# Attention on eight cores: dividing by the softmax sums straight from PSUM

### What does this kernel compute?

```python
scores = jnp.einsum('bkgsd,bktd->bkgst', qg, k) * scale
scores = jnp.where(causal[None, None, None], -jnp.inf, scores)
p = jax.nn.softmax(scores, axis=-1)
out = jnp.einsum('bkgst,bktd->bkgsd', p, v)
out = out.reshape(b, N_HEADS, s, D_HEAD).transpose(0, 2, 1, 3).reshape(b, s, D_MODEL)
return bitlinear(out, Wo)   # quantises each row by its largest absolute value
```

### Which lines change?

The two copies from the `pv` banks to `pvs` go, and so does `pvs`. For each bank in turn VectorE takes the reciprocal of two sums and multiplies two heads, both reading PSUM; the multiply gives the bank free. Before, the copies gave the banks free, and one reciprocal of four sums and one multiply of four heads read `pvs`. VectorE then waits for both multiplies ahead of the reduction.

```diff
-            pvs = [sb(f"a_pvs{i}", [128, 4, VW], F32, st) for i in range(2)]
...
-                        p = pvs[u % 2]
-                        v.wait_ge(s_pv0, u + 1)
-                        v.tensor_copy(p[:, 0:2, 0:DH + 1],
-                                      pv[0][:, 0:2 * VW].rearrange("p (a b) -> p a b", b=VW)
-                                      [:, :, 0:DH + 1]).then_inc(s_c0, 1)
-                        v.wait_ge(s_use, n + 1)
-                        v.tensor_copy(p[:, 2:4, 0:DH + 1],
-                                      pv[1][:, 0:2 * VW].rearrange("p (a b) -> p a b", b=VW)
-                                      [:, :, 0:DH + 1]).then_inc(s_c1, 1)
+                        c_ = ctx[pos_of[i] % 3][:, kv * 512:(kv + 1) * 512]
+                        for hb in range(2):
+                            v.wait_ge((s_pv0, s_use)[hb], (u + 1, n + 1)[hb])
+                            p = pv[hb][:, 0:2 * VW].rearrange("p (a b) -> p a b", b=VW)
+                            r = rs[:, 2 * hb:2 * hb + 2]
+                            ch.step(v.reciprocal(r, p[:, :, DH]))
+                            ch.settle()
+                            a2, b2 = broadcast_tensor_aps(p[:, :, 0:DH],
+                                                          r.rearrange("p (h o) -> p h o", o=1))
+                            v.tensor_tensor(c_[:, hb * 256:(hb + 1) * 256]
+                                            .rearrange("p (h d) -> p h d", d=DH), a2, b2, ALU.mult
+                                            ).then_inc((s_c0, s_c1)[hb], 1)
+                        v.wait_ge(s_c0, u + 1)
                         v.wait_ge(s_c1, u + 1)
-                        ch.step(v.reciprocal(rs[:], p[:, :, DH]))
-                        ch.settle()
-                        c_ = ctx[pos_of[i] % 3][:, kv * 512:(kv + 1) * 512]
-                        a2, b2 = broadcast_tensor_aps(p[:, :, 0:DH],
-                                                      rs[:].rearrange("p (h o) -> p h o", o=1))
-                        ch.step(v.tensor_tensor(c_.rearrange("p (h d) -> p h d", d=DH), a2, b2,
-                                                ALU.mult))
-                        ch.settle()
```

### What did one profiled run look like?

One profiled execution on the slowest core, in us unless ns is written; L12 is line 12 of the kernel. 1 busy time (PEld: TensorE's weight loads), 2 busy tenths in 40 slices (PEclk: granted clock), 3 DMA queues, 4 the chain that ended last, 5 costly groups with the idle time before them and its releaser, 6 DMA issues. The chain is left out here.

```text
span 3165.4 us, 47610 instructions; the slowest of 8 cores (3156.7 to 3165.4 us)
## 1 busy us (share of the span) xinstructions
PE 3072.2 (97%) x18034; PEld 1552.7 (49%) x18034; DVE 1166.3 (37%) x1739; ACT 1038.8 (33%) x1019; POOL 402.8 (13%) x445
## 2 busy tenths in 40 slices
PE   6999999999999999999999989999996999999998
PEld 3444444444444444444444444444544656666664
DVE  4222222235222226666311105555437634332222
ACT  4010101022112224444211011111225667888890
POOL 0000000011111110000111102222210011010003
PEclk9999999999999999999999999999998999999999
DMA  8867666768998888888899836665733333332216
GB/s 204 165 154 158 145 155 153 158 148 199 211 218 186 186 192 198 191 193 186 199 210 218 181 111 202 205 192 193 240 134 100 94 107 102 95 88 61 64 58 200
DMA packets 133515, 510.89 MB, mean 161 GB/s; under 512 B 15152, under 2 KB 15536, under 8 KB 117936
## 3 DMA queue, kind: packets, MB, share of 16 engines
q1 hardware_dynamic: 90672, 356.84, 34.8%
q0 software_dynamic: 40320, 142.62, 28.3%
q10 hardware_dynamic: 2304, 8.39, 0.9%
HBM read 566.52 MB, written 79.69 MB: 204 GB/s over the span
## 5 line engine op out<-in xcount | busy, mean ns | idle before, releaser
L323 PE MATMUL f_pg<-xnT,f_ring 128*128 128x512 bf16 x2816 | 638.1, 380 | 3.4 <-ACT xnT L385 3.4
L333 PE MATMUL f_pu<-xnT,f_ring 128*128 128x512 bf16 x2816 | 636.5, 379 | 0.4 <-DVE hdnT L490 0.4
L1071 ACT ACTIVATE a_pp<-a_psc 128x1024 bf16<-128x1024 f32 x544 | 554.0, 1023 | 158.6 <-PE a_psc L1041 135.7
L323 PEld LDWEIGHTS f_pg<-xnT,f_ring 128*128 128x128 bf16 x2816 | 275.5, 98 | 336.0 <-issue 6.0
L333 PEld LDWEIGHTS f_pu<-xnT,f_ring 128*128 128x128 bf16 x2816 | 275.3, 98 | 333.0 <-issue 0.8
L490 DVE SCALAR_TENSOR_TENSOR hdnT<-f_pu,c_us,f_sg 128x512 bf16<-128x512 f32 x176 | 132.2, 751 | 737.6 <-PE f_pu L333 731.2
L395 ACT ACTIVATE f_sg<-f_pg,c_gs 128x512 bf16<-128x512 f32 x176 | 120.9, 687 | 795.3 <-PE f_pg L323 794.9
L1020 PEld LDWEIGHTS a_pv<-vaug,a_pp 128*128 128x128 bf16 x4352 | 292.6, 99 | 157.9 <-issue 48.9
L1020 PE MATMUL a_pv<-vaug,a_pp 128*128 128x129 bf16 x4352 | 343.9, 222 | 22.2 <-DVE a_pp L1174 12.7
L747 PE MATMUL k_pg<-k_xqT,k_ring 128*128 128x512 bf16 x1536 | 339.6, 379 | 0.0
L1041 PE MATMUL a_psc<-a_q,kT 128*128 128x512 bf16 x1088 | 330.0, 386 | 9.5 <-DMA a_q<-q_scr 7.8
(11 more groups left out here) (83 smaller groups left out, 1901.7 us busy)
## 6 DMA issues: line engine op xcount, KB each, us to landing
f_ring<-gu_w POOLq DMA_DIRECT2D x176, 512.0 KB, 7.5
f_xw<-at_w SPq DMA_DIRECT2D x80, 1024.0 KB, 8.3
k_ring<-tern SPq DMA_DIRECT2D x128, 512.0 KB, 5.6
f_xw<-x_perm SPq DMA_DIRECT2D x32, 1024.0 KB, 6.5
f_ring<-dn_w POOLq DMA_DIRECT2D x64, 512.0 KB, 8.3
a_ring<-tern SPq DMA_DIRECT2D x64, 512.0 KB, 3.8
tern<-f_xqb SPq DMA_DIRECT2D x40, 512.0 KB, 9.0
f_xT<-xT_own SPq DMA_DIRECT2D x32, 512.0 KB, 7.8
```

The lines of the kernel that those rows point to most:

```text
L323: mm = t.matmul(pg[E % 2][:], wt[:, dt, :], xnT[:, dt, tc * 512:(tc + 1) * 512], start=(dt == 0), stop=(dt == NDT - 1))
L333: mm = t.matmul(pu[E % 2][:], wt[:, dt, :], xnT[:, dt, tc * 512:(tc + 1) * 512], start=(dt == 0), stop=(dt == NDT - 1))
L1071: a.activation(pp[n % 4][:], psc[n % 2][:], AF.Exp).then_inc(s_exp, 1)
```

### How fast was the old version?

| | before |
|---|---|
| median of 3 runs | 3169.41 us |
| lowest and highest | 3166.39, 3633.81 us |
| profiled execution, its time | 3167.01 us |
| its span, slowest core | 3165.4 us |
| PE, DVE, ACT, POOL busy | 97%, 37%, 33%, 13% |

### What happened to the run time?

The kernel needs nearly the same time, 0.41% more.

The changed kernel takes 3180.72 us (median of 7 runs), the kernel before 3167.22 us (median of 7): 1.0041 times as long, 95% interval 1.0028 to 1.0054. So it is slower by 13.5 us, a small loss well outside the noise. In some executions of these kernels the cores of one die show a lower clock and the time is longer (0.98 against 0.99 in one of the changed kernel that took 3240.07 us), so the ratios and intervals here compare undisturbed executions alone, and the plain median of the kernel in experiment 4, 3278.11 us, holds disturbed ones.

The account below looks back on a forecast made before the run. The prediction took TensorE's waits for PSUM banks to bound the later attention units and VectorE to pace the first 16. From 3169 us, plus 18 lost, less 7 won, it gave 3180 us, range 3166 to 3197.

Parts of the forecast that it names:

- The step that in some 50 of 64 units the copies come back in time: Attention stage, unit's end: TensorE waits for copies only 14 times, 9.4 us; slack some 0.4 and 0.25 us.
- The step that the half-size multiply from PSUM takes 0.42 us and frees the banks at 0.70 and 1.32 us: Unit's end: reciprocal 0.18, settling gap 0.10, multiply 0.42 us hold each bank; copies freed them at 0.43 and 0.78.
- The term of 18 us for 48 later units: Later attention units: TensorE waits about 0.5, 0.3 or 0.1 us for late banks, about 18 us added.
- The term of 7 us won in the first 16 units, and in them only: First 16 attention units, where VectorE paces TensorE: reduction starts 0.5 us earlier, 7 us taken back.
- The way to a clearly slower kernel: Strided PSUM multiply takes twice the estimate, second bank 0.84 us later still: 3235 us; slower by over 2%, chance 0.03.

Follow-up runs that it names:

- experiment 4: Kernel before, with only the second PSUM bank given free by the multiply and not by its copy, no work added; 1.0162 times as long as before.

### Why the prediction came out right, and which of its terms were off

The forecast was 3180 us, and 3180.72 was measured. The mechanism held: later banks cost time, and VectorE's shorter unit gives some back. That the number hit within 1 us is luck. The forecast's sum started from 3169 us, where the median of seven is 3167.22, and added a net 11 us (18 lost, 7 won), where 13.5 were measured; the two errors nearly cancel. Behind the 13.5 lie some 22.7 us lost through the late banks and 9.2 won: with the banks freed early and VectorE's work in a unit as in the changed kernel, a kernel that leaves out the division took 3158.06 us.

**The main cause.** TensorE waits at the start of each unit for the two PSUM banks that hold the sums of the unit before, and without the copies VectorE holds the second bank until 1.30 us after its first read instead of 0.76. That costs 0.50 us in each of the last 32 units, 16.1 us together. It is shown from both sides: in the kernel just named, with the banks freed early again and the multiplies still reading PSUM, that stretch took 551.3 us (550.6 before); with copies and arithmetic in SBUF as before, but the banks freed as late as in the changed kernel, it took 567.2 us (566.7 in the changed one).

**The step that in some 50 of 64 units the copies come back in time.** Too many, though the list of waits reads so. In the kernel before, in 27 of the 48 later units on core 0, all of the last 16 among them, the fifth V matmul of a unit, the first that needs the second bank, starts 0.15 us after the second copy ends: there was no slack. One of the last 16 units:

```profile
2906.23 0.42 DVE L1113 COPY a_pvs<-a_pv 128x258 f32<-128x258 f32 x1
...
2906.49 0.69 PE L1020 MATMUL a_pv<-vaug,a_pp 128*128 128x129 bf16 x8
```

The eight matmuls span 0.69 us where they span 0.62 unhindered, and no wait is listed. The forecast counted slack from the end of the copy and left out the 0.15 us that pass until the matmul starts.

**The step that the half-size multiply from PSUM takes 0.42 us and frees the banks at 0.70 and 1.32 us.** Right: 0.42 us, and free at 0.69 and 1.30. In the Trainium skill, "VectorE: DVE Perf Modes", section "Rules for kernel authors", an elementwise operation on a matmul's output either accepts the rate of a PSUM source or has it copied to SBUF first if many operations follow. In these traces a copy brings no speed: a 512-element multiply takes 0.69 us with an operand in PSUM and 0.69 from SBUF, and VectorE's work fell by 36.2 us without the copies. But that weighs only VectorE's time; here the time for which the bank is held decided.

**The term of 18 us for 48 later units: about 0.5, 0.3 and 0.1 us with one, two and three projection matmuls in between.** Near, and each price a little low. From the last V matmul of a unit to the fifth of the next, the changed kernel takes 0.55 us longer than the kernel before with one projection matmul in between (20 units), 0.40 with two (15) and 0.19 with three (7; medians on core 0). All 48 units together are 21.2 us longer there, 16.1 in the last 32 and 5.1 in the 16 ahead. (The forecast's prices make 15.2 us for those 42 units; its working does not show the rest of the 18.) The 0.15 us from the release to the matmul were left out here too: where the forecast has 0.3, a unit with two projection matmuls lost 0.39.

**The term of 7 us won in the first 16 units, and in them only.** The net gain there is half as much, 3.8 us. VectorE's unit is 0.54 us shorter, but a part goes back through the same late banks: with the banks freed early these units took 60.6 us, against 63.2 in the changed kernel and 67.0 before. So about 6.4 us were won, near the 7, and 2.6 returned, which the forecast left out. The "only" was wrong: the next 16 units took 161.4 us with the banks freed early, against 166.6 before, so 5.2 us were won there, which the forecast put at nothing; in the changed kernel the late banks took 4.5 of them back (165.9). The granted clock rose as well and may account for a part of these gains: over the first 16 units it was 0.88 before and 0.91 after, over the next 16 it was 0.98 and 1.00, medians of the eight cores. In the first 16 units that part can only be small, since at a like clock (0.87 to 0.88) cores took 66.9 to 67.1 us before and 63.9 after. The change in these 16 units alone took 3163.91 us, 0.9989 of before (0.9978 to 1.0).

**The way to a clearly slower kernel**, a PSUM multiply of twice the time, did not come: 0.42 us. Its price of about 1 us for 1 us of later release was of the right kind. With the second bank freed at 1.83 us, the last 32 units lost 1.04 us each and the kernel is 1.0162 times as long as before.

**Reading the waits.** The list of waits shows 10.4 us before the V matmuls in the later part, and the last 32 of its 48 units alone lost 16.1 us. In one unit 0.39 us were lost and 0.22 listed. The Trainium skill, "Perfetto Trace Analysis", section "Tensor Engine Instruction (MATMUL, LD_WEIGHTS)", says that the ends of TensorE's instructions are estimated and not observed; that fits these rows, where a matmul of 0.22 us covers the first part of a pause. Starts of instructions, compared between two traces, gave the whole loss.

### What carries over to other kernels?

When TensorE reuses a PSUM bank, count how long VectorE holds it from the last matmul to the release, beside how much VectorE works: here 36 us less work cost 13.5 us. A copy that looks superfluous can be what hands the bank back soon, since it has nothing to wait for but the matmuls; in the change a reciprocal and a settling wait come ahead of each multiply that frees a bank. Taking them off that path brought 22.7 us, but in a kernel that leaves out the division; no complete kernel does that here. Before leaving a copy out, measure the slack from two rows of the timeline, the release of the bank and the first matmul of the next use, in the stretch where TensorE is the busiest, and take off the 0.15 us that passed between them here at the least. A list of waits without that bank does not show that there is slack.

### What did the runs show of the hardware?

VectorE's reciprocal of two elements took 0.16 us read from PSUM (161 ns, median in the changed kernel) and 0.17 from SBUF (166 ns, with the reciprocals behind the multiplies), so here reading a small operand from PSUM costs no more. From the end of the VectorE instruction that frees a bank to the start of a matmul that waits for it 0.14 to 0.15 us pass, in the changed kernel, in both kernels in which only the release was moved, and in the last 16 units of the kernel before.
